# Two local-attention layers, full attention, two local-attention layers again: finer semaphore waits, products opened per bank, and new engine orders

### What is the reference?

```python
def _layernorm(x, axis=-1, eps=1e-05):
    m = jnp.mean(x, axis=axis, keepdims=True)
    v = jnp.var(x, axis=axis, keepdims=True)
    return (x - m) / jnp.sqrt(v + eps)

def _layer(x, wqkv, qs, ksc, wo, lg, lb, w1, b1, w2, b2):   # C 128, T 256
    h = shift_token(x)                       # second half of the channels one token later
    q, k, v = jnp.split(h @ wqkv, 3, axis=-1)                # 8 heads of 64
    q = l2norm(q) * qs
    k = l2norm(k) * ksc
    q, k = rotary_xpos(q, k)
    o = local_attention(q, k, v)             # windows of 64, the one before included
    x = x + o @ wo
    h = shift_token(x)
    h = (h - mu) / jnp.sqrt(var + 1e-05) * lg + lb
    a, g = jnp.split(h @ w1 + b1, 2, axis=-1)
    return x + (a * jax.nn.gelu(g, approximate=False)) @ w2 + b2

def _L0_attn_ref(x, Wq, bq, Wk, bk, Wv, bv, Wo, bo):         # 16 heads of 8, causal
    scores = jnp.einsum('bhqd,bhkd->bhqk', q, k) / np.sqrt(HD)
    weights = jax.nn.softmax(jnp.where(causal, scores, -jnp.inf), axis=-1)
    return jnp.einsum('bhqk,bhkd->bhqd', weights, v).reshape(Bx, Tx, Cx) @ Wo + bo

x = x + 0.5 * _L0_ffn_ref(_layernorm(x), ...)    # _layer twice, l = 0 and 1
x = x + _L0_attn_ref(_layernorm(x), ...)
x = x + 0.5 * _L0_ffn_ref(_layernorm(x), ...)
```

### Which lines change?

1. Waits. LNT and STATE transpose each 128 tokens once their half of NORM is done. WO multiplies each half of the tokens once its heads are copied. V waits for each copied half of the probabilities, T for each two blocks of X. W2 waits for each hidden chunk. S and E write their masks before they wait for their factors. Full-attention S waits for the pieces that it reads.
2. Split products. The two products with the high part run before the wait for the low part, and the low one comes last. Where a bank holds two results (W1, QF, VALF), only the first product of the bank opens it.
3. The inverse of the softmax sums is a step of its own (B) ahead of V's scaling. SPLIT after STATE reads the PSUM bank, shifted by one column, and no longer the copy in SBUF.
4. Local masks shrink from 128x512 to 128x256 elements and are made ahead of the first layer norm on GpSimd; the full masks follow right after it, with half the selects at twice the size. ScalarE and VectorE clear the buffers that GpSimd and VectorE cleared.
5. All engine orders and bank numbers are new. The texts hold 71 unread products in place of 115. GpSimd makes the low parts of q and v of the first layer, VectorE that of k.

```diff
-            def split_matmul(dst, hi, lo, w_hi, w_lo, moving_weights):
-                for n, (h, w) in enumerate(((hi, w_hi), (lo, w_hi), (hi, w_lo))):
-                    lhs, rhs = (h, w) if moving_weights else (w, h)
-                    last = nc.tensor.matmul(dst, lhs, rhs, start=(n == 0), stop=(n == 2))
-                return last
+            def high_products(dst, hi, w_hi, w_lo, moving_weights, opens):
+                for n, w in enumerate((w_hi, w_lo)):
+                    lhs, rhs = (hi, w) if moving_weights else (w, hi)
+                    nc.tensor.matmul(dst, lhs, rhs, start=(opens and n == 0), stop=False, skip_group_check=True)
+
+            def low_product(dst, lo, w_hi, moving_weights):
+                lhs, rhs = (lo, w_hi) if moving_weights else (w_hi, lo)
+                return nc.tensor.matmul(dst, lhs, rhs, start=False, stop=True, skip_group_check=True)
+
+            def wait_low(prepared):
+                name = "low_ready" if prepared[0] == "SPLIT" else "split_ready"
+                pe.wait_ge(sems[name], count(name, prepared))
...
                 if kind == "WO":
                     w, o = wo[:, DENSE_LAYER[what]], o_t[set_of(step)]
-                    for c in range(CHUNKS):
-                        last = nc.tensor.matmul(bank[:, 0:T], w[:, c], o[:, c], start=(c == 0), stop=(c == CHUNKS - 1))
+                    for heads in sorted((("V", s, ph - 1, t) for t in range(TILES)), key=lambda x: count("heads_copied", x)):
+                        tok = slice(P * heads[3], P * (heads[3] + 1))
+                        pe.wait_ge(sems["heads_copied"], count("heads_copied", heads))
+                        for c in range(CHUNKS):
+                            last = nc.tensor.matmul(bank[:, tok], w[:, c], o[:, c, tok], start=(c == 0), stop=(c == CHUNKS - 1))
...
                 if kind in ("LNT", "STATE"):
+                    at = 1 if kind == "STATE" else 0
+                    if at:
+                        nc.tensor.matmul(bank[:, 0:1], zeros[:, 0:P], zeros[:, 0:1], start=True, stop=True)
                     for t in range(TILES):
-                        last = nc.tensor.transpose(bank[:, P * t:P * (t + 1)], normal[s][:, t], ident[:])
+                        pe.wait_ge(sems["normed"], count("normed", last_step({"NORM"}, step), TILES - 1 - t))
+                        last = nc.tensor.transpose(bank[:, at + P * t:at + P * (t + 1)], normal[s][:, t], ident[:])
...
                 if kind == "W1":
                     l = DENSE_LAYER[what]
+                    products = []
                     for m, at0 in ((HC + n, 0), (n, T)):
                         at, rows = w1_cols(m)
-                        last = split_matmul(bank[0:rows, at0:at0 + T], hi[:], lo[:], w1_hi[:, l, at:at + rows],
-                                            w1_lo[:, l, at:at + rows], False)
+                        products.append((bank[0:rows, at0:at0 + T], w1_hi[:, l, at:at + rows], w1_lo[:, l, at:at + rows]))
+                    gate, value = products
+                    high_products(gate[0], hi[:], gate[1], gate[2], False, True)
+                    high_products(value[0], hi[:], value[1], value[2], False, False)
+                    wait_low(prepared)
+                    low_product(gate[0], lo[:], gate[1], False)
+                    last = low_product(value[0], lo[:], value[1], False)
                 if kind == "W2":
                     l = DENSE_LAYER[what]
-                    for c, rows in enumerate(HID_ROWS):
-                        last = nc.tensor.matmul(bank[:, 0:T], w2[0:rows, l, c], hidden[0:rows, c], start=(c == 0), stop=(c == HC - 1))
+                    chunks = sorted(range(HC), key=lambda c: count("hidden_ready", ("W1", s, ph, c)))
+                    for c in chunks:
+                        pe.wait_ge(sems["hidden_ready"], count("hidden_ready", ("W1", s, ph, c)))
+                        last = nc.tensor.matmul(bank[:, 0:T], w2[0:HID_ROWS[c], l, c], hidden[0:HID_ROWS[c], c],
+                                                start=(c == chunks[0]), stop=(c == chunks[-1]))
...
+            for k in range(SETS):
+                nc.scalar.activation(between[k][0:HALF, 0], zeros[0:HALF], ACT.Copy)
+            nc.scalar.activation(spaced[:, 0].rearrange("p c q -> p (c q)"), zeros[:], ACT.Copy)
+            last = nc.scalar.activation(spaced[:, 1].rearrange("p c q -> p (c q)"), zeros[:], ACT.Copy)
+            for w in range(2):
+                last = nc.scalar.activation(wqk_hi[:, w].rearrange("p c q -> p (c q)"), zeros[:], ACT.Copy)
+            last.then_inc(pads_zeroed, 1)
...
+            def invert_sums(step):
+                unit = ("N",) + step[1:]
+                u = PROBS_OF[unit]
+                dve.wait_ge(sems["probs_ready"], later("probs_ready", exps_of(unit)))
+                nc.vector.reciprocal(prob_inv[:, u], prob_sum[:, u]).then_inc(sems["inverses_ready"], 1)
...
-                nc.vector.reciprocal(prob_inv[:, u], prob_sum[:, u]).then_inc(sems["vector_step"], 1)
-                dve.wait_ge(sems["vector_step"], count("vector_step", step))
+                dve.wait_ge(sems["inverses_ready"], count("inverses_ready", inverses_of(step)))
```

More of the change, by code:

```diff
@@ L194 @@
[L194 to L198, removed]
@@ new lines @@
+READY.0.0.13.0.0 LNT.0.2.0.2.0 B.1.1.0.0.0 V.1.1.0.1.0 FOLD.0.0.1.1.0 READY.0.0.20.0.0 B.1.1.1.0.0 V.1.1.1.1.0
+W1.0.2.0.2.0 W1.0.2.1.2.0 W1.0.2.2.2.0 W2.0.2.0.1.0 SPLIT.0.2.0.1.0 WO.1.2.0.1.0 LNH.1.2.0.1.0 Q.0.2.0.3.0 Q.0.2.1.3.0
+NORM.1.2.0.0.0 Q.0.2.0.2.0 LNT.1.2.0.2.0 Q.0.2.0.4.0 Q.0.2.1.2.0 W1.1.2.0.2.0 Q.0.2.3.3.0 W1.1.2.1.2.0 Q.0.2.2.3.0
+W1.1.2.2.2.0 Q.0.2.1.6.0 W2.1.2.0.1.0 Q.0.2.2.2.0 SPLIT.1.2.0.1.0 X.0.3.0.0.0 X.0.3.1.0.0 Q.0.2.3.2.0 Q.0.2.3.4.0
+Q.1.2.0.2.0 Q.1.2.1.2.0 Q.1.2.1.3.0 Q.1.2.0.3.0 Q.1.2.1.4.0 X.0.3.2.0.0 B.0.3.0.0.0 X.0.3.3.0.0 V.0.3.0.1.0
@@ new lines @@
+SPLIT.0.6.0.1.0 Q.0.6.1.3.0 Q.0.6.0.2.0 Q.0.6.0.3.0 Q.0.6.1.2.0 Q.0.6.1.4.0 Q.0.6.1.6.0 V.1.5.1.3.0 V.1.5.0.3.0
+Q.0.6.3.3.0 V.1.5.2.3.0 V.1.5.3.3.0 Q.0.6.3.2.0 Q.0.6.3.4.0 WOF.1.6.0.1.0 LNX.1.6.0.0.0 Q.0.6.2.3.0 NORM.1.6.1.0.0
+Q.0.6.2.2.0 SPLIT.1.6.0.1.0 X.0.7.1.0.0 X.0.7.0.0.0 Q.1.6.0.3.0 Q.1.6.0.2.0 Q.1.6.1.2.0 Q.1.6.0.4.0 Q.1.6.3.2.0
+Q.1.6.1.3.0 B.0.7.0.0.0 X.0.7.2.0.0 Q.1.6.3.3.0 X.0.7.3.0.0 Q.1.6.2.3.0 V.0.7.0.1.0 Q.1.6.1.6.0 Q.1.6.2.2.0
+B.0.7.1.0.0 Q.1.6.3.4.0 Q.1.6.2.4.0 Q.1.6.3.6.0 Q.1.6.2.6.0 V.0.7.1.1.0 X.1.7.0.0.0 X.1.7.3.0.0 X.1.7.2.0.0
@@ new lines @@
+WO.0.8.0.1.0 LNH.0.8.0.1.0 X.1.7.1.0.0 NORM.0.8.0.0.0 B.1.7.1.0.0 LNT.0.8.0.2.0 V.1.7.1.1.0 B.1.7.0.0.0 V.1.7.0.1.0
+W1.0.8.1.2.0 W1.0.8.0.2.0 W1.0.8.2.2.0 W2.0.8.0.1.0 SPLIT.0.8.0.1.0 WO.1.8.0.1.0 LNH.1.8.0.1.0 Q.0.8.1.2.0
+NORM.1.8.0.0.0 Q.0.8.1.3.0 Q.0.8.0.3.0 LNT.1.8.0.2.0 Q.0.8.3.3.0 Q.0.8.0.2.0 W1.1.8.0.2.0 Q.0.8.0.4.0 W1.1.8.1.2.0
+Q.0.8.2.3.0 W1.1.8.2.2.0 Q.0.8.3.2.0 W2.1.8.0.1.0 Q.0.8.3.4.0 SPLIT.1.8.0.1.0 Q.0.8.2.2.0 Q.0.8.2.4.0 X.0.9.0.0.0
+Q.1.8.0.3.0 X.0.9.1.0.0 Q.1.8.0.2.0 Q.1.8.1.3.0 Q.1.8.0.4.0 Q.1.8.2.3.0 Q.1.8.1.2.0 X.0.9.3.0.0 Q.1.8.1.4.0
@@ L283 @@
 JOINED_ON_DVE = {x[1:] for x, part, _ in DVE_TEXT if x[0] == "Q" and part == ADDS}
+MADE_ON_DVE = {x[3] for x, _, _ in DVE_TEXT if x[0] == "READY"}
 SCALED_ON_DVE = {x[1:] for x, part, _ in DVE_TEXT if x[0] == "Q" and part == SCALING}
@@ L345, in rotated_for, with stacked_for @@
     return [("R", s, ph - 1, n) for n in range(2 * (t + 1))]
+def stacked_for(step):
+    _, s, ph, n = step
+    return [("QF", s, ph - 1, k) for k in (range(4) if n == 0 else (n - 1, n + 1))]
 def values_for(step):
@@ L585, in emits @@
         "STATE": [{}, {"state_set": 1}],
-        "SPLIT": [{"high_ready": 1}, {"low_ready": 1}],
+        "SPLIT": [{"high_ready": 2}, {"low_ready": 1}],
         "Q": [{}, {"squares_ready": 1}, {"rope_parts": 1}, {"squares_summed": 1}, {joined(step): 1}, {"pool_step": 1, "norms_ready": 1},
@@ L997, in make_masks_full @@
                 for rows in (slice(0, HALF), slice(HALF, P)):
-                    for half in range(2):
-                        select(mask_full[rows, half:half + 1], HALF * half, -1, 1, ALU.is_ge, MASKED)
-                        select(mask_turned[rows, half:half + 1], -HALF * half, 1, -1, ALU.is_ge, MASKED)
+                    for mask, step, chan in ((mask_full, -1, 1), (mask_turned, 1, -1)):
+                        nc.gpsimd.affine_select(out=mask[rows], in_=mask[rows], compare_op=ALU.is_ge, fill=MASKED, base=0,
+                                                pattern=[[chan * HALF, 2], [step, P]], channel_multiplier=chan).then_inc(cleared, 1)
+                        n += 1
+                pool.wait_ge(cleared, n)
                 nc.gpsimd.memset(pool_mark[:], 0.0).then_inc(sems["masked"], 1)
-            def clear_pads():
-                nc.gpsimd.memset(wqk_hi[:].bitcast(F32), 0.0)
-                nc.gpsimd.memset(wqk_lo[:].bitcast(F32), 0.0).then_inc(pads_zeroed, 1)
             def make_masks_local():
@@ L1015, in make_masks_local @@
                 for rows in (slice(0, HALF), slice(HALF, P)):
```

(94 more changed lines are left out.)

275 lines of the change are left out of this document (132 added, 143 removed).

### What did one profiled run look like?

One profiled execution on the slowest core, in us unless ns is written; L12 is line 12 of the kernel. 1 busy time (PEld: TensorE's weight loads), 2 busy tenths in 40 slices (PEclk: granted clock), 3 DMA queues, 4 the chain that ended last, 5 costly groups with the idle time before them and its releaser, 6 DMA issues.

```text
span 259.8 us, 6708 instructions; the slowest of 8 cores (258.6 to 259.8 us)
## 1 busy us (share of the span) xinstructions
PE 238.6 (92%) x2478; PEld 175.9 (68%) x2478; DVE 200.7 (77%) x447; ACT 177.8 (68%) x529; POOL 127.5 (49%) x153
## 2 busy tenths in 40 slices
PE   6799998998989999899999999899999989999984
PEld 2476777785766878585755655587787757688862
DVE  7799986658999765689968649999655899975462
ACT  2457998945599997170784394798984549998630
POOL 3679991688999940202100009899110699911010
PEclk9889999999999999999999999999999999999999
DMA  5706600000040020000000000013000002110001
GB/s 112 213 0 146 196 4 3 0 3 0 0 114 20 0 64 3 0 4 0 0 3 0 4 3 0 3 36 86 6 0 3 0 0 64 43 25 0 3 11 30
DMA packets 6695, 7.77 MB, mean 30 GB/s; under 512 B 844, under 2 KB 4360, under 8 KB 6664
## 3 DMA queue, kind: packets, MB, share of 16 engines
q1 hardware_dynamic: 6664, 7.36, 11.3%
HBM read 3.94 MB, written 0.26 MB: 16 GB/s over the span
## 4 chain that ended last, share of the span: by engine, by line
PE 49%; DVE 22%; ACT 13%; issue 11%; POOL 3%; POOLq 0%; ACTq 0%
PE bank L1501 11%; ACT probs L1104 5%; PE unread L1743 4%; DVE parts L1406 4%; PE bank L1687 4%; PE bank L1638 4%; PE bank L1590 3%; PE bank L1718 3%; PE bank L1737 3%; PE bank L1609 3%; DVE sums L1414 3%; PE bank L1548 2%; PE bank L1566 2%; DVE h_lo L1395 2%; DVE neg_full L1291 2%
## 5 line engine op out<-in xcount | busy, mean ns | idle before, releaser
L962 POOL TENSOR_TENSOR rstd<-rstd,neg_half 128x2 f32<-128x2 f32 x14 | 10.1, 718 | 99.7 <-DVE rstd L1355 99.5
L970 POOL TENSOR_TENSOR sums<-sums,neg_half 128x8 f32<-128x8 f32 x32 | 54.7, 1710 | 2.7
L1104 ACT ACTIVATE probs<-bank,neg_max 128x128 f32<-128x128 f32 x128 | 45.5, 398 | 0.2
L1743 PE MATMUL unread<-zeros 128*128 128x512 bf16 x115 | 37.9, 411 | 2.0 <-POOL ident L951 2.0
L1406 DVE TENSOR_TENSOR parts<-bank,rope 128x1024 f32<-128x1024 f32 x32 | 38.7, 1217 | 0.1
L1104 ACT ACTIVATION_READ_ACCUMULATOR probs<-bank,neg_max 128x1 f32 x128 | 30.5, 238 | 0.0
L1176 ACT ACTIVATE squares<-bank 128x512 f32<-128x512 f32 x32 | 19.2, 602 | 11.3 <-PE bank L1501 11.0
L1501 PE MATMUL bank<-wqkv_hi,h_hi 128*128 128x512 f32 x48 | 21.9, 456 | 5.1 <-DVE h_lo L1395 4.9
L1291 DVE TENSOR_REDUCE neg_max<-bank 128x4 f32<-128x512 f32 x32 | 21.4, 685 | 5.5 <-PE bank L1566 5.5
L1414 DVE TENSOR_REDUCE sums<-squares 128x8 f32<-128x512 f32 x32 | 21.4, 679 | 3.6 <-ACT squares L1176 3.6
L1737 PE MATMUL bank<-ident,parts 128*128 128x128 f32 x128 | 19.0, 277 | 2.5 <-POOL parts L983 2.2
(11 more groups left out here) (168 smaller groups left out, 613.3 us busy)
## 6 DMA issues: line engine op xcount, KB each, us to landing
between<-val SPq DMA_DIRECT2D x24, 128.0 KB, 2.4
raw_qkv<-in_L_ffn_wqkv_dram SPq DMA_DIRECT2D x3, 256.0 KB, 4.6
raw_qkv<-in_L_ffn_wqkv_dram SPq DMA_DIRECT2D x1, 768.0 KB, 8.1
raw_w<-in_L_ffn_w_dram SPq DMA_DIRECT2D x2, 341.0 KB, 5.0
wo<-in_L_ffn_wo_dram SPq DMA_DIRECT2D x2, 256.0 KB
x_sb<-in_L_attn_x_dram SPq DMA_DIRECT2D x2, 128.0 KB, 3.1
rope<-in_rope_dram SPq DMA_DIRECT2D x1, 256.0 KB, 5.9
w<-in_L_ffn_w_dram SPq DMA_DIRECT2D x2, 128.0 KB
```

The source lines that it names most:

```text
L970: nc.gpsimd.tensor_tensor(sums[:, u], sums[:, u], neg_half[:], ALU.pow).then_inc(sems["norms_ready"], 1)
L1104: last = nc.scalar.activation(probs[:, u, row], bank[:, P * n:P * (n + 1)], ACT.Exp, bias=neg_max[:, u, row:row + 1], accum_out=prob_sum[: ...
L1743: nc.tensor.matmul(unread[:], zeros[:, 0:P], zeros[:], start=True, stop=True)
```

### What were the times without the change?

| what | before |
|---|---|
| median of 3 runs | 262.65 us (261.52 to 262.76) |
| the profiled execution, its own time | 261.68 us |
| its span, slowest core (all cores) | 259.8 us (258.6 to 259.8 us) |
| TensorE busy | 238.6 us (92%), 2478 products |
| VectorE busy | 200.7 us (77%) |
| ScalarE busy | 177.8 us (68%) |
| GpSimd busy | 127.5 us (49%) |
| the chain that ended last, by engine | PE 49%, DVE 22%, ACT 13%, issue 11%, POOL 3% |
| mean granted clock of the slowest core | 0.993 |

### What was expected?

The prediction took dependence chains, not one engine's work, as the bound. Its terms of 4, 3.5, 2.5, 3 and 1 us came to 14 us, of which it counted two thirds, 9.5 us: 253 us, range 246 to 260 us.

### Did it help?

New time over old: 0.9473, so faster.

| what | before | after |
|---|---|---|
| median, slowest core | 262.70 us (4 runs) | 248.44 us (248.34 to 248.72, 4 runs) |
| ratio after to before | | 0.9473 (95% interval 0.9441 to 0.9505) |
| spans of the cores, profiled execution | 258.6 to 259.8 us | 244.9 to 246.4 us |
| TensorE busy, of it unread products | 238.6, 37.9 us | 229.6, 25.0 us |
| VectorE, ScalarE, GpSimd busy | 200.7, 177.8, 127.5 us | 196.1, 180.2, 127.4 us |

A forecast was written before the change was run, and what follows sets the result against it.

The forecast's parts named there:

- Bound by dependence chains, not by one engine's work: Whole kernel: TensorE does about 201 us of useful work in 259.8 us, about 59 us are filler or idle.
- Products that run ahead of the low part, 4 us: Split products no longer wait for the low part: about eight places on the path at 0.5 us, 4 us.
- WO by halves, 3.5 us: WO's first half runs ahead of the last copy: about 0.9 us at about four places, 3.5 us.
- W2 by chunks, 2.5 us: Two of W2's three products move ahead of the last hidden chunk: 0.9 us at about three places, 2.5 us.
- the rest 3 us: Earlier reciprocals, transposes by halves, masks ahead of their waits and SPLIT from the bank: 3 us together.
- One microsecond in the first 40 us: GpSimd and VectorE both nearly full there, so masks made while GpSimd is idle help little: 1 us.
- Two thirds of 14 us reach the end: With two streams in one fixed order, part of a gain is only waited out by the other: 9.5 us counted.
- The way to the other side, 267 us: Order laid out for other durations, early-listed steps block engines, clock falls in gaps: about 267 us; chance of slower 0.10.

### Why was the prediction right, and what it mis-sized?

The main cause of the measured outcome, 262.7 to 248.4 us: finer waits and new orders that rely on them, neither of which does it alone. New code under the old orders took 262.61 us (ratio 0.9948, 0.9878 to 1.0018). Old waits under the new orders took 264.12 us (ratio 1.0068). Both together took 248.44 us (ratio 0.9473). On the cores at full clock the code alone is worth 1.7 us, the orders with the old waits (but the smaller masks and the separate softmax inverse kept) cost 1.7 us, and both together are worth 13.1 us (258.8 to 245.7 us).

- **Bound by dependence chains, not by one engine's work.** Right. TensorE's busy time without unread products is 200.7 us before and 204.6 us after, while the time fell by 14.3 us.
- **Products that run ahead of the low part, 4 us.** Right in mechanism and nearly in size, under the new orders. The group's idle time fell from 5.1 to 0.8 us. With the low product put second again the cores at full clock lose 3.3 us. The median loses 6.3 us, 254.77 us, because that kernel also met stretches of a lower clock.
- **WO by halves, 3.5 us; W2 by chunks, 2.5 us; the rest 3 us.** Together 9 us were named. With all these waits coarse again the kernel lost 12.3 us. W2 was mis-sized: coarse alone, it cost 5.3 us (253.69 us), with TensorE waiting 7.3 us for hidden chunks in eight places. The prediction took 0.9 us at about three places, but the chain of the kernel before holds W2 in six (at 56, 68, 102, 198, 249 and 254 us), and six times 0.9 us is 5.4 us. It holds WO in six as well, not in four. That count fits only the new orders: under the old ones all the code together gave 1.7 us. There TensorE waited only 1.0 us for hidden chunks, as other work or unread products ran ahead of W2. The old order has `W1.0.2.2.0.5 WO.1.2.0.0.1 W2.0.2.0.0.3`, with WO's 1.9 us in between; the new one has `W1.0.2.2.0.2 V.1.1.1.2.0 W2.0.2.0.0.1`, with a transpose of 0.6 us. In the last round ten unread products ahead of W2 became three. What the new order buys is that this other work need not be there. WO and the smaller ones were not run one by one; the trace of the kernel with coarse waits has 2.7 us of waiting ahead of WO, 2.4 us ahead of V and 2.3 us ahead of T.
- **One microsecond in the first 40 us.** This is the step that failed. In the median of the cores the first WO's sum came at 37.8 us, not 44.2 us, 6.4 us earlier. The prediction read that GpSimd and VectorE were nearly full (19.13 and 18.77 of 20 us) and took that for a bound. They were busy, but in part with the wrong stream's work first. On the slowest core the first stream's last attention product was done at about 38.3 us and scaled at 40.47 us, as VectorE was held by a piece of the second stream that waited for GpSimd; with the new orders that takes 0.05 us. This step holds 2.1 us of the lead, and one turn fewer ahead of WO 0.6 us. The other 3.7 us is there before that product ends: 2.1 us at the first split product, where the wait for the low part is 1.0 us of it, and 1.6 us that was not taken apart. The orders give 5.1 us here with the old waits, the code nothing with the old orders. That masks made while GpSimd has nothing to do help little was right: they and two low parts moved back cost 0.7 us (249.10 us).
- **Two thirds of 14 us reach the end.** The forecast of 253 us was 4.6 us too high, though in its range. That the full 14 us is so near the measured 14.3 us is luck: the early term was some 5 us too small and W2's 3 us, and these terms overlap, so that they cannot be summed to judge the discount. Under the old orders it should have been far larger: of the code's terms about 1.7 us reached the end on the cores at full clock, and none of it can be told by the median. A sum of terms with one discount for the order says little, as waits and order don't add.
- **The way to the other side, 267 us** by steps that block and a lower clock. It did not come: the kernel after has mean clocks of 0.997 to 1.000 in its profiled execution, with 71 unread products in place of 115. With all the waits coarse the new orders do turn slower, 264.12 us, and that is by blocking, as the cores at full clock span 260.5 us there against 258.8 us before.

### What carries over to other kernels?

In an engine that works in a written order, a finer wait pays little where the order has other work there, and here an order packed for fine waits was 0.7% slower than the old one once the waits were coarse: change both together, and judge neither alone. That an engine is busy does not make it the bound: it may be working on the stream that is not next; look for the step whose input is long ready and ask what stands ahead of it on its own engine. To find which wait an order leans on, make one coarse and read who waits ahead of it; here W2's was worth 5.3 of 14.3 us.

### What did the runs show of the hardware?

- **A lower clock on two cores.** New code under the old orders ran in two groups, 259.4 to 259.5 us and 262.6 to 263.2 us. In five of its ten runs two neighbouring cores were at 0.965 to 0.967, and in one all four cores of a die. In the profiled execution cores 2 and 3 span 260.9 and 261.1 us at mean clocks of 0.966 and 0.967, the other six 256.3 to 257.0 us. The stretches of core 3, the granted clock behind the busy times:

```profile
210.00:220.00 10.00, 9.35 (x99) 6.98 (x102) 9.06 (x14) 8.90 (x22) 9.59 (x10) 0.91 0.29 68
220.00:230.00 10.00, 10.00 (x151) 7.81 (x144) 9.73 (x16) 9.48 (x42) 5.79 (x6) 0.81 0.01 2
230.00:240.00 10.00, 10.00 (x141) 9.11 (x141) 4.11 (x13) 8.52 (x32) 0.69 (x1) 0.81 0.06 15
```

  It fell to 0.81 in a stretch with TensorE busy 9.35 of 10 us and stayed there to the end, 4 us in the core's span. Cores 0 and 1 of the same die kept 0.99 and 1.00 from 215 to 257 us. The Trainium skill, "TensorE: Matmul & The Clock Gate", section "Seeing it yourself", tells of a peak-current limiter that takes the whole die to 13/16 of the clock. The ratio agrees with the 0.81 here; the whole die does not, as two of its four cores kept full clock, and the measurement decides.
- **A lower clock for 5 us.** With the low product put second, core 2 had TensorE busy 3.90 of 5 us from 20 to 25 us, and its clock was then 0.71; core 6, busy 4.36 of 5 us, kept 1.00 and was done 4.3 us earlier (248.4 against 252.7 us), a second such stretch of core 2 at 0.66 (125 to 130 us) included. Core 2, then core 6:

```profile
20.00:25.00 5.00, 3.90 (x48) 2.24 (x47) 5.00 (x9) 5.00 (x17) 4.84 (x4) 1.00 0.99 257
25.00:30.00 5.00, 4.21 (x50) 3.54 (x50) 2.91 (x5) 2.74 (x12) 4.83 (x6) 0.71 0.91 228
...
125.00:130.00 5.00, 4.65 (x57) 2.50 (x57) 2.81 (x6) 3.09 (x7) 0.00 (x0) 0.66 0.00 0
```

```profile
20.00:25.00 5.00, 4.36 (x55) 2.64 (x53) 5.00 (x9) 5.00 (x17) 4.84 (x5) 1.00 0.88 263
25.00:30.00 5.00, 5.00 (x92) 4.34 (x91) 4.98 (x9) 4.96 (x24) 4.76 (x6) 1.00 0.78 195
```

  TensorE's idle time alone does not explain it: the kernel after had 3.72 of 5 us in the same stretch on its core 7 and kept 1.00. The kernel before had such a stretch too, 0.66 from 10 to 15 us on core 3: its first WO's sum came at 45.14 us, against 44.2 us in the median of the cores. What sets it off stays open.
- **VectorE beside GpSimd.** The subtraction that makes the low part of the state took 0.42 us in the median of sixteen, but its first two, at 9.52 and 10.30 us of the kernel before, took 0.77 us each, while GpSimd ran its mask selects (8.61 to 11.57 us):

```profile
9.52 1.55 DVE L1395 TENSOR_TENSOR h_lo<-state,h_hi 64x256 fp32r<-64x256 f32 x2 [1.21 <-ACT h_hi L1154]
```

  The Trainium skill, "SBUF — State Buffer", section "SBUF: two separate sides", says that a VectorE operation with two SBUF inputs and a GpSimd operation that reads SBUF block each other; the row agrees. In the kernel after, the same subtraction reads PSUM after STATE and took at most 428 ns, although GpSimd ran mask selects beside it there too (7.83 to 9.87 us). The first split product of the kernel before came right behind this subtraction, with TensorE idle for 1.43 us.
